# Three scales moved ahead of the last gather in a decoder layer with 32 experts

### What is the reference?

```python
def _layernorm(x, axis=-1, eps=1e-05):
    m = jnp.mean(x, axis=axis, keepdims=True)
    v = jnp.var(x, axis=axis, keepdims=True)
    return (x - m) / jnp.sqrt(v + eps)

x = _layernorm(x + _L0_attn_ref(x, ...))
x = _layernorm(x + _L0_xattn_ref(ctx_1024, ctx_1024, x, mask, ...))
x = _layernorm(x + _L0_ffn_ref(x, ...))   # per expert: silu(gate) * up, down, weighted sum over a token's 8 experts
```

### Which lines change?

After `put_rows` of expert 30, POOL makes the scales of sets 5, 6 and 7 before it waits for those rows to land and issues the gather of expert 31's old rows. The scales of sets 8 and 9 stay behind the gather. Nothing else differs.

```diff
             put_rows(NX - 2, 0)
+            scales(5)
+            scales(6)
+            scales(7)
             pool.wait_ge(cur_done, count(NX - 1, 2, 2))
             gather_old(NX - 1, 1)
-            for n in range(5, SETS):
-                scales(n)
+            scales(8)
+            scales(9)
             pool.wait_ge(st_out, GROUPS * 16)
             put_late(0, 0)
             pool.wait_ge(st_late, CC * 16)
             put_late(1, 1)
```

### What did one profiled run look like?

The page is one execution under the profiler, slowest core; times in us unless marked ns, Lnnn a source line. Parts: engine busy times, 40 slices in busy tenths (PEclk is TensorE's granted clock), DMA queues, the critical chain, the costliest instruction groups (busy, mean ns, idle before and its releaser), DMA issues.

```text
span 1927.6 us, 43260 instructions
## 1 busy us (share of the span) xinstructions
PE 1815.8 (94%) x15510; PEld 1080.1 (56%) x15510; DVE 1172.6 (61%) x2173; ACT 976.7 (51%) x1969; POOL 1215.3 (63%) x1008
## 2 busy tenths in 40 slices
PE   7999999999999999999996769999999999999990
PEld 4776676667666776777664434444444444444440
DVE  5546778777877787778776744444444444444463
ACT  6766666676657665766663303333333333333343
POOL 3766766777677667866775036556666555655544
PEclk9999999999999999999998789999999999999995
DMA  7776776566556655665656379999999999999895
GB/s 236 146 135 116 139 136 145 114 149 143 136 118 144 148 130 126 137 153 127 131 119 144 126 198 260 238 236 237 233 239 238 236 239 240 250 245 238 207 299 200
DMA packets 613678, 348.31 MB, mean 181 GB/s; under 512 B 519536, under 2 KB 542064, under 8 KB 611568
## 3 DMA queue, kind: packets, MB, share of 16 engines
q1 hardware_dynamic: 584224, 274.09, 60.0%
q0 software_dynamic: 29392, 73.42, 16.7%
HBM read 160.77 MB, written 61.34 MB: 115 GB/s over the span
## 4 chain that ended last, share of the span: by engine, by line
PE 86%; DVE 3%; DMA 3%; issue 3%; POOL 2%; ACT 2%; SPq 1%; POOLq 0%; DVEq 0%; ACTq 0%
PE bank L705 61%; PE bank L1171 12%; PE bank L771 5%; PE bank L743 5%; PE bank L899 1%; PE bank L715 1%; PE bank L806 1%; DMA acc_rows<-arena_wo,cur_to 1%; DVE x1T L2279 0%; DMA arena_r<-acc_rows,cur_to 0%; DMA arena_a<-stage 0%; POOL arena_p L2562 0%; DMA stage<-wvT 0%; POOL acc_rows L2568 0%; PE bank L843 0%
## 5 line engine op out<-in xcount | busy, mean ns | idle before, releaser
L705 PE MATMUL bank<-arena_x,arena_wo 128*128 128x256 f16 (+1 forms) x4224 | 611.2, 303 | 9.6 <-ACT qk L1216 5.7
L705 PEld LDWEIGHTS bank<-arena_x,arena_wo 128*128 128x128 f16 x4224 | 407.8, 98 | 199.1 <-issue 11.0
L2351 POOL TENSOR_TENSOR arena_p<-arena_p 128x512 f16<-128x512 f32 x256 | 328.8, 1306 | 109.5 <-ACT arena_p L1235 109.4
L2568 POOL DMA_INDIRECT acc_rows<-arena_wo,cur_to x120 | 236.2, 1969 | 227.4 <-ACT arena_wo L1565 199.9
L1620 DVE SCALAR_TENSOR_TENSOR arena_wo<-stage,arena_wo 128x3072 f16<-128x3072 f32 (+2 forms) x70 | 175.5, 2508 | 288.7 <-ACT arena_wo L1303 280.1
L705 PE MATMUL bank<-arena_v,arena_wo 128*128 128x512 f16 x1152 | 252.8, 381 | 16.6 <-DMA arena_v<-arena_p 16.6
L1171 PE MATMUL bank<-arena_wo 128*128 128x512 f16 x1152 | 254.1, 379 | 0.2 <-DVE arena_wo L2256 0.2
L2346 POOL TENSOR_TENSOR qk<-qk 128x512 f16<-128x512 f32 x128 | 162.1, 1267 | 115.1 <-ACT qk L1216 114.9
L1226 ACT ACTIVATE arena_p<-bank,s_neg 128x256 f32<-128x256 f32 x512 | 203.0, 504 | 15.7 <-DVE s_neg L1653 13.4
L1214 ACT ACTIVATE qk<-bank,bqkv 128x256 f32<-128x256 f32 x256 | 122.9, 480 | 153.4 <-PE bank L705 152.9
L705 PEld LDWEIGHTS bank<-arena_v,arena_wo 128*128 128x128 f16 x1152 | 112.8, 98 | 154.2 <-issue 19.2
(11 more groups left out here) (196 smaller groups left out, 2349.9 us busy)
## 6 DMA issues: line engine op xcount, KB each, us to landing
stage<-wguT SPq DMA_DIRECT2D x31, 1536.0 KB, 9.2
stage<-wdnT SPq DMA_DIRECT2D x31, 768.0 KB, 11.9
arena_x<-xT SPq DMA_DIRECT2D x16, 512.0 KB, 4.2
arena_r<-x_rows SPq DMA_DIRECT2D x16, 512.0 KB, 5.2
stage<-ctxT SPq DMA_DIRECT2D x16, 512.0 KB, 4.4
x_rows<-arena_r SPq DMA_DIRECT2D x16, 512.0 KB, 3.0
acc_rows<-arena_r SPq DMA_DIRECT2D x16, 512.0 KB, 3.3
stage<-arena_p SPq DMA_TRANSPOSE x256, 3.3
```

The costliest lines, as they stand in the source:

```text
L705: mm = pe.matmul(out_ap, lhs(a, i), rhs(c, i), start=(n == 0 and i == 0), stop=(n == 2 and i == chunks - 1))
L2351: gp.tensor_tensor(halves[:, j % 2, h, 1, :], probs[:, j % 2, h].rearrange("p t k -> p (t k)"), halves[:, j % 2, h, 0, :], ALU.subtract).t ...
L2568: gp.indirect_dma_start(acc_rows, bass.IndirectOffsetOnAxis(ap=cur_to[:, k, c:c + 1], axis=0), y[:, k, c, :], None, compute_op=ALU.add).th ...
```

### How long did it take before?

| | |
|---|---|
| time, median of 3 runs | 1928.68 us (1926.61 to 1929.32) |
| the profiled execution's own time | 1929.34 us |
| its span in the trace | 1927.6 us |
| busy: PE (TensorE), DVE, ACT, POOL | 94%, 61%, 51%, 63% |
| mean granted TensorE clock | 0.973 of full speed |

### What was predicted before the run?

The end was taken to hang on GpSimd's order of work, with TensorE nearly done. At most 6.5 us saved, less 1 us for group 5's store, left 5.5 us: 1923.2 us, a gain of 0.28%, range 1921 to 1927.

### What happened to the run time?

Change in run time: -0.22%.

| | before | after |
|---|---|---|
| median | 1929.45 us (20 runs, 1926.61 to 1939.67) | 1925.43 us (20 runs, 1921.26 to 1936.09) |
| ratio | | 0.9978, 95% interval 0.9968 to 0.9987 |
| profiled span | 1927.6 us | 1923.5 us |

By the ratio the kernel is 0.22% faster, by the medians 4.0 us.

A forecast was written before the change was run, and what follows sets the result against it.

The forecast's parts named there:

- The scales fit into the idle time: GpSimd before expert 31's gather: scales 5 to 7, 1.29 us each, fit the idle 5.67 us, ending near 1888.8, gather free at 1889.7.
- The gain comes through ScalarE and the last store: ScalarE starts set 5 about 1885.3, finishes set 7 by 1894.1; group 7's store lands about 1902.7, before scales 9 end.
- 6.5 us saved at most, ahead of any price: GpSimd before the late rows: the 6.91 us wait for the last store becomes about 0.4 us of issue.
- The price of stores beside the gather: Group 5's store, at 1889 to 1892, runs together with the gather on which scales 9 depend: 1 us charged.
- the issue ahead of the late rows: GpSimd after scales 9: about 0.4 us of issue remains of the 6.91 us wait for the last store.
- The slower case: Scales delay the gather 3.9 us, it lands in 8.4 us; scales 9 over 8 us later, near 1931 us; slower 0.03.

### Why was the prediction right, and what it mis-sized?

The main cause of the 4.0 us is a wait that left the path. GpSimd may scatter the late rows (those of experts 30 and 31, normalised apart from the groups) only when all eight groups are stored. Before the change it idled 6.91 us for the last store, because the scales that ScalarE needs from group 5 on stood behind the wait for expert 30's rows and the gather of expert 31's old rows. Three of them, moved into the 5.67 us that GpSimd idled there, let ScalarE go on 10 us earlier (set 5 at 1885.54 instead of 1895.87), and the wait shrank to 0.61 us of issue. Of these 6.30 us, 2.12 were lost again: the last piece of the gather of expert 31's old rows took 5.79 us instead of 3.67, because group 6's store, now early, ran beside it, and on that gather hang the last scales. That leaves 4.18 us. Within the traces, the stretch from GpSimd's last issue of expert 30's rows to its first issue of late rows ("the stretch" below) became 4.19 us shorter. Each stretch is read from one trace.

- **The scales fit into the idle time: right.** The forecast had the three moved scales end near 1888.8 and the gather start unmoved, at 1889.7; they ended at 1888.97, and the gather started 0.08 us later than before, in traces that already stand 0.12 us apart at the scatter before it.
- **The gain comes through ScalarE and the last store: right.** With only one scale moved the stretch fell by 2.87 us, with two by 5.76 us: for each, the time that ScalarE needs for one set of 512 rows (2.93 us). Had it been GpSimd's own time for the scales (1.29 us each), it would have been 1.3 and 2.6 us. The third moved scale has no such step left to give, because then the chain over the gather, expert 31's sums and scales 9 ends last; with the store that slowed the gather held back, it gave 0.49 us (22.57 to 22.08 us).
- **6.5 us saved at most, ahead of any price: right in size.** With all three scales moved and the stores of groups 6 and 7 held until the gather had landed, the stretch was 6.25 us shorter.
- **The price of stores beside the gather: the term that was mis-sized, and put on the wrong store.** This is most of why the gain stayed below the 5.5 us forecast. The prediction charged 1 us to group 5's store, at 1889 to 1892. That store cost nothing on the path: with one or two scales moved it ran at the same place and no later store met the gather, and VectorE began expert 31's sums 3.84 and 3.87 us after the issue of the gather's last piece, against 3.81 before the change. The prediction's own times had ScalarE through set 7 at 1894.1, so group 6's store had to go out there, half a microsecond after the gather's last piece, and the sum has no term for that meeting. It cost 2.12 us, and holding it back gave 2.06 us back in the trace. So 1.12 us are missing here; another 0.21 us are the issue ahead of the late rows, 0.61 us where the forecast had 0.4. Together that is 1.33 us, and the trace's 4.19 us are 1.31 short of 5.5; the medians' 4.0 us differ from the trace by less than the runs spread. That the time still came near is in part luck: the 1 us charged to a store that cost nothing covered about half of what the store left out of the sum cost.
- **The slower case: did not come.** It had the scales delay the gather by 3.9 us, which they did not, and the gather land in 8.4 us under the stores. The second half came in part: the slowest piece took 5.79 us.

Over whole runs the differences between the changed kernels are not shown. Each against the kernel before as it ran beside it, the medians gained 4.0 us with three scales moved, 4.6 with two, 4.3 with three and the stores held, and 2.0 with one. The intervals of all four ratios overlap, and for two scales moved the interval (0.9963 to 1.0009) includes no change. The 1.6 and 2.1 us by which the stretch is shorter with two scales moved and with the stores held rest on one trace of each.

The Trainium skill, page "DMA: Bandwidth & Descriptors", section "Issuing engines are not separate DMA queues", says that DMAs issued by the scalar, sync or GpSimd engine end up on the same 16 DMA engines and interleave there. The trace agrees that they share the engines: from 1893 to 1899.5 us SyncE's queue moved 1.05 MB and GpSimd's queue 0.87 MB, and both paid: the gather's last piece took 5.79 us instead of 3.67, group 6's store 5.5 us to landing against 3.9 when it was held until the gather had landed. The sharing was not even: from 1895.6 to 1898.1 us the store's queue moved 0.80 MB and the gather's 0.09.

### What carries over to other kernels?

An in-order engine that waits for a DMA is a place for work that other engines need: what to look for is not the time of the moved instruction (1.29 us) but that of the engine it releases (2.93 us a set). Moving work earlier also moves the transfers behind it: write down when each of them will now be issued, and see which of them meets the one gather on the path. Here VectorE waited for all four pieces of the gather, so what met the last one counted: the store a few microseconds earlier was free, and the next one cost a third of the gain (2.12 of 6.30 us).

### What did the runs show of the hardware that was not expected?

A store of 1 MB issued 1.2 to 1.3 us ahead of the gather's first piece cost the path nothing. In the three kernels in which no later store met the gather (one scale moved, two moved, stores held) the first piece took 4.2 to 4.3 us, where no piece took over 3.7 us before the change, but the last one took 3.71 to 3.73 us against 3.67.

The same size of store issued 0.48 us after the issue of the last piece began stretched that piece from 3.67 to 5.79 us. Being issued first did not put the piece first on the DMA engines. By 1896.1 us the gather's queue had moved 0.79 MB, as much as three of its four pieces of 0.26 MB; in the next microsecond it moved 0.02 MB and the store's queue 0.35 MB. In the kernel before, the gather's first packet came 1.6 to 1.8 us after its first issue began (1889.71 us); by that, an estimate, the last piece, issued at 1893.65 us, was due to move from 1895.2 to 1895.5 us. The store, issued at 1894.13 us, had its first packet between 1895.1 and 1895.2 us. So a store issued later on another queue can move most of its bytes ahead of a gather's piece issued 0.48 us before it. Why the engines served the store first is not shown.
